# DLRM forward pass on one core: low pairs of odd half tiles by duos, high pairs by two rows, and the early stages laid out anew

## The chip, the core and the metric

The kernel runs on one core of a Trainium2 chip. The metric is device time in microseconds (us) of one launch, from runs without a profile; the kernel before takes 179.35 us (median of 3 runs, 179.18 to 179.45). Its engines are TensorE (PE, with weight loads shown apart as PEld), VectorE (DVE), ScalarE (ACT), GpSimd (POOL) and SyncE (SP). Each runs its own instruction list in order and waits on semaphores for the others.

## The reference

A batch of 512 rows goes through a recommendation model in fp32:

```python
def mlp(x, Ws, bs):                      # every layer ends in relu
    for W, b in zip(Ws, bs): x = relu(x @ W + b)
    return x
dense_out = mlp(dense, [bw0, bw1, bw2], ...)           # 13 -> 512 -> 256 -> 128
emb = emb_tables[arange(26)[None, :], sparse]          # 26 table rows of 128 for each batch row
features = concatenate([dense_out[:, None, :], emb], 1)  # 27 features of 128
inter = einsum('bnd,bmd->bnm', features, features)     # 27 x 27 products for each batch row
concat = concatenate([dense_out, inter[:, upper triangle]], -1)  # 128 + 351 columns
out = mlp(concat, [tw0, tw1, tw2, tw3, tw4], ...)      # 479 -> 1024 -> 1024 -> 512 -> 256 -> 1
```

## The kernel before

**Tiling.** The batch is four tiles (k) of 128 rows, and each tile two half tiles ("subs" s, 64 rows each): eight subs, even ones first in their tile. For each sub POOL issues 13 gathers (`emb`, line 412), each bringing two table rows for 64 batch rows. PE transposes them (stages `F`, s, j for j = 0 to 3, line 441) and ACT or DVE copies them to `FT` (`put_features`, line 613). Gathers go through a ring of 19 buffers.

**Pairs.** Stage `G` (line 464) multiplies, for each of 64 batch rows, the features by themselves: 64 small matmuls of 26 by 26 into a PSUM bank, four of them at a time in strips of 32 output partitions. Sub 1 alone is in `SPLIT`: its low pairs (`GL`, features below 14, which need only `F` 0 and 1) and its high pairs (`GH`) are two runs of 64 matmuls. fp32 matmuls show as two MATMUL records each, so a run of 64 is 128 records.

**From pairs to X.** `EL` (line 627, DVE and ACT half each) copies the low pairs to `low`; `EX` (line 642) copies the high ones straight into `X`. The low ones need other partitions, so five DMAs for each sub (`move_rows`, line 358, and `move_last`, line 363) move them from `low` into `X`. They are issued by SP, except that in subs 3, 5 and 7 ACT issues two of the five (stage `LM`). When all is there, stage `X` on DVE (lines 726 and 728) splits the sub's half of `X` into a high and a low fp32r part, `Xhi` and `Xlo`.

**Top layers.** `M`, k, layer, n, a, b (line 493) are products of one layer's blocks a to b for half n of its output: three matmuls of 512 columns for each block (hi by hi, hi by lo, lo by hi). `Z` on DVE takes the bank to `z`, `A` is the transposition back (PE line 515, then relu on ACT, line 820), `L` on DVE (line 754) the low part. `M3` (line 504) is the last product and `Y` the closing dot product. Block 0 of layer 0 is the dense output `D`; for tiles 1 to 3 it is computed ahead (`ZD`, line 565).

**Weights.** 17 pieces of the top weights are loaded by SP; ACT makes the high part (`C`, line 791), and DVE the low part (`W` with the help of PE, line 555, for the first 12 pieces, `R` for the others, line 691).

**Order.** `stages()` writes one list of stages by hand, and each engine walks the same list and does its part of each stage. So an instruction that waits holds all that stands behind it in the list on its engine.

Of the kernel before, what the change touches and what calls it, by code (L numbers as in the profile page):

```python
# [7 lines left out]
P = 128  # L8
# [21 lines left out]

FEATURES = 1 + NUM_SPARSE
SLOTS = 32

HIGH = 15
SETS_T = 3
LOW_ROWS = [14, 11, 8, 5]
LOW_J = [12, 9, 6, 3]
LAST_SLOT, LAST_ROWS = 16, 2
NLOW = HIGH - 1
LOW_MOVES = 5  # L40

SP_MOVES = 3

# [3 lines left out]
GCHUNK = GROUPS // 2  # L47
GBUFS = 2

# [5 lines left out]
SPLIT = (1,)  # L55
RING = 19
# [10 lines left out]
PIECE_LAYER = [0] * 4 + [1] * 8 + [3] + [2] * 4  # L67
# [8 lines left out]
def stages():  # L76
# [7 lines left out]
    def gram(kind, s):  # L84
        return [(kind, s, c) for c in range(2)]

    def zd(k, n):
        return [("ZD", k, n)]

    order = [("BT",), ("B0", 0), ("B0", 1), ("B0", 2), ("B0", 3), ("B1", 0, 0, 2), *cast(0), *w(0), ("B1", 0, 2, 4),  # L90
             *cast(1, 2), *w(1), ("G2", 0), ("B1", 1, 0, 2), *w(2), *cast(3), ("B1", 1, 2, 4), *w(3),
             *cast(4), ("G2", 1), ("F", 0, 0), *w(4), ("B2", 0, 1), *cast(5), ("F", 0, 1), *w(5), ("B2", 1, 2), *cast(6), ("BD",),
             ("D0", 0), *w(6), ("F", 0, 2), ("DS",), *cast(7), *w(7), ("F", 0, 3), *cast(8), *w(8), *gram("G", 0),
             *cast(9, 10), ("EL", 0), ("F", 1, 0), ("EX", 0, 0), ("EX", 0, 1), *w(9), ("D0", 1), ("F", 1, 1),
             *w(10), *cast(11), *gram("GL", 1), ("EL", 1), *w(11), *zd(1, 0), ("F", 1, 2), *zd(2, 0), ("F", 1, 3),
             ("X", 0), *zd(1, 1), *gram("GH", 1), *cast(12), ("EX", 1, 0), ("EX", 1, 1), *zd(3, 0),
             ("M", 0, 0, 0, 0, 1), ("M", 0, 0, 1, 0, 1), ("X", 1), *zd(2, 1), *zd(3, 1), *cast(13)]
    for k in range(TILES):
# [26 lines left out]

        more = k + 1 < TILES
        order += m(0, 0, 1, 4) + (f(0, 1) if k == 1 else []) + z(0, 0) + before(("A", k - 1, 2, 0), ("L", k - 1, 2, 0)) + m(0, 1, 1, 3)
        order += turn(0, 0) + m(0, 1, 3, 4) + lo(0, 0) + z(0, 1) + before(("M3", k - 1))
        if k == 0:
            order += f(0, 0) + f(0, 1) + w(12) + m(1, 0, 0, 2) + turn(0, 1) + cast(14) + lo(0, 1) + f(0, 2) + d(0) + w(13)  # L130
            order += m(1, 0, 2, 4) + cast(15) + f(0, 3) + w(14) + m(1, 1, 0, 1) + cast(16) + g("G", 0) + e("EL", 0)
            order += m(1, 1, 1, 4) + e("EX", 0, 0) + e("EX", 0, 1) + d(1) + w(15) + f(1, 0) + m(1, 0, 4, 7) + w(16)
# [65 lines left out]
def low_gram(s):  # L198

    kind = "GL" if s in SPLIT else "G"  # L200
    return G_JOB[kind, s], 1 + G_CHUNK[kind, s, 1]

# [684 lines left out]
```

## Time and profile before

| | |
|---|---|
| median of 3 runs | 179.35 us |
| profiled execution, its own time | 180.88 us |
| span of that execution | 178.8 us |
| PE busy | 160.0 us (89%), 1846 matmuls |
| ACT busy | 74.9 us (42%) |
| DVE busy | 91.3 us (51%) |
| POOL busy | 101.3 us (57%) |

The profile shows one execution; its times are counted from the start of the span. "Idle before" is time in which an engine did nothing, with the instruction that ended it; "issue" stands for time in which the engine waited for nothing that the profile shows. The granted clock is given as a share of full speed (2.4 GHz), where 0.50 is the lower level, 1.2 GHz. DMA-issuing instructions are not counted as busy, but they hold their queue's engine.

### The profile page before, as it was taken

The numbers are of one execution on the slowest core, as the hardware profiler recorded it, in microseconds if no ns is written. First come the engines' busy times: TensorE is split into PE (matmuls) and PEld (weight loads), VectorE is DVE, ScalarE is ACT, GpSimd is POOL, SyncE is SP. The second block draws the span as 40 slices with busy tenths as digits, with TensorE's granted clock in tenths as the row PEclk, the third lists the DMA queues.
The fourth block names the chain that finished last, engine by engine and source line by source line (L and its number), as shares of the span: only waits on it lengthen the run. The fifth ranks groups of instructions, "written<-read, shape, count | busy, mean of one in ns | idle before, by whom it ended". The sixth has DMA issues, their size and how long they took to land.

```text
span 178.8 us, 4614 instructions
## 1 busy us (share of the span) xinstructions
PE 160.0 (89%) x1846; PEld 124.3 (70%) x1846; DVE 91.3 (51%) x233; ACT 74.9 (42%) x170; POOL 101.3 (57%) x112
## 2 busy tenths in 40 slices
PE   0899958399699899975999999999999999999994
PEld 0445625167578687764797787889778887888983
DVE  3324786955445779465153634735363564432322
ACT  2666585756423764425032632632263361111100
POOL 4777777777777777777777777777772000000000
PEclk9999999859879999999699999999999999999999
DMA  3999999933821222223222322322231000000000
GB/s 81 318 379 390 389 329 294 339 86 62 291 59 47 44 58 54 55 56 60 50 56 50 64 55 54 63 50 57 50 66 34 4 7 4 0 0 0 4 0 0
DMA packets 9554, 18.14 MB, mean 101 GB/s; under 512 B 3863, under 2 KB 5143, under 8 KB 9406
## 3 DMA queue, kind: packets, MB, share of 16 engines
q1 hardware_dynamic: 5840, 10.98, 17.5%
q0 software_dynamic: 3328, 6.82, 17.0%
q8 instruction: 15, 0.25, 0.6%
q10 hardware_dynamic: 366, 0.05, 0.2%
q14 instruction: 5, 0.04, 0.1%
HBM read 17.60 MB, written 0.00 MB: 98 GB/s over the span
## 4 chain that ended last, share of the span: by engine, by line
PE 73%; POOL 10%; issue 8%; DMA 5%; DVE 3%; DVEq 0%
PE psO L493 47%; POOL emb L412 10%; PE psG L464 7%; PE psT L441 5%; PE psT L515 5%; DMA emb<-in_tables,rows 4%; PE psT L504 3%; PE psT L565 3%; PE psT L555 1%; DVE X L642 1%; DMA sp_idx<-in_sparse 1%; DVE z L748 0%; PE psT L582 0%; DVE low L627 0%; DVE psT L766 0%
## 5 line engine op out<-in xcount | busy, mean ns | idle before, releaser
L412 POOL DMA_INDIRECT emb<-in_tables,rows x104 | 100.1, 963 | 33.0 <-issue 30.2
L493 PE MATMUL psO<-whi,hhi 128*128 128x512 f32 (+1 forms) x104 | 41.7, 401 | 0.0
L493 PE MATMUL psO<-whi,hlo 128*128 128x512 f32 (+1 forms) x104 | 39.0, 375 | 0.0
L493 PE MATMUL psO<-wlo,hhi 128*128 128x512 f32 (+1 forms) x104 | 38.9, 374 | 0.0
L820 ACT ACTIVATE hhi<-psT 128x512 fp32r<-128x512 f32 (+1 forms) x21 | 12.1, 578 | 46.2 <-PE psT L515 46.2
L754 DVE SCALAR_TENSOR_TENSOR hlo<-psT,hhi 128x512 fp32r<-128x512 f32 (+1 forms) x21 | 14.0, 666 | 23.8 <-ACT hhi L820 23.7
L493 PEld LDWEIGHTS psO<-whi,hlo 128*128 128x128 f32 x104 | 19.6, 188 | 3.7
L493 PEld LDWEIGHTS psO<-whi,hhi 128*128 128x128 f32 x104 | 19.6, 189 | 3.3 <-issue 0.3
L493 PEld LDWEIGHTS psO<-wlo,hhi 128*128 128x128 f32 x104 | 19.7, 189 | 2.5
L613 ACT COPY FT<-psT 128x512 f32<-128x512 f32 x24 | 14.6, 626 | 16.0 <-PE psT L441 15.9
L684 DVE TENSOR_TENSOR wlo<-raw,psT 128x512 fp32r<-128x512 f32 x24 | 15.3, 683 | 10.8 <-PE psT L555 10.7
L642 ACT COPY X<-psG 16x32 f32<-16x32 f32 (+4 forms) x80 | 15.6, 219 | 8.9 <-issue 4.9
L464 PE MATMUL psG<-FT 128*26 128x26 f32 (+2 forms) x1152 | 15.2, 190 | 4.6 <-issue 3.4
L464 PEld LDWEIGHTS psG<-FT 128*26 128x26 f32 (+1 forms) x1152 | 12.6, 103 | 9.5 <-issue 7.4
L441 PE MATMUL psT<-ident,emb 128*128 128x128 f32 x104 | 16.6, 279 | 2.7 <-DMA emb<-in_tables,rows 2.7
L791 ACT CAST whi<-raw 128x1024 fp32r<-128x1024 f32 x17 | 17.3, 1045 | 1.4 <-DMA raw<-in_tw 1.4
L642 DVE COPY X<-psG 16x32 f32<-16x32 f32 (+4 forms) x80 | 15.7, 215 | 3.7 <-PE psG L464 2.6
L441 PEld LDWEIGHTS psT<-ident,emb 128*128 128x128 f32 x104 | 12.8, 143 | 6.2 <-issue 2.5
L627 ACT COPY low<-psG 14x224 f32<-14x224 f32 x16 | 8.8, 550 | 18.6 <-PE psG L464 18.5
L748 DVE TENSOR_TENSOR z<-psO,wide 128x512 f32<-128x512 f32 (+1 forms) x13 | 8.5, 651 | 15.1 <-PE psO L493 13.7
L627 DVE COPY low<-psG 14x224 f32<-14x224 f32 x16 | 8.8, 548 | 10.4 <-PE psG L464 10.2
L555 PE MATMUL psT<-whi,ident_r 128*128 128x512 f32 x24 | 11.9, 572 | 2.1 <-ACT whi L791 2.0
(78 smaller groups left out, 178.1 us busy)
## 6 DMA issues: line engine op xcount, KB each, us to landing
raw<-in_tw SPq DMA_DIRECT2D x17, 512.0 KB, 9.9
emb<-in_tables,rows POOLq DMA_INDIRECT x104, 3.0
wide<-in_wide_row SPq DMA_DIRECT2D x1, 1024.0 KB, 4.7
b<-in_bw SPq DMA_DIRECT2D x1, 512.0 KB, 3.5
b<-in_bw SPq DMA_DIRECT2D x1, 128.0 KB, 3.5
X<-low SPq DMA_DIRECT2D x8, 10.5 KB
X<-low SPq DMA_DIRECT2D x8, 8.2 KB
X<-low SPq DMA_DIRECT2D x8, 6.0 KB
```

The costliest lines, as they stand in the source:

```text
L412: nc.gpsimd.indirect_dma_start(out=emb[:, n % RING, :], out_offset=None, in_=tables, in_offset=bass.IndirectOffsetOnAxis(ap=rows[:, n:n + ...
L441: last = nc.tensor.transpose(ps[:, P * i:P * i + P], emb[:, n % RING, :], ident[:, :])
L464: last = nc.tensor.matmul(psG[m % GBUFS][32 * q:32 * q + rows, NUM_SPARSE * g + js.start:NUM_SPARSE * g + js.stop], features[:, 0:rows], f ...
L493: last = nc.tensor.matmul(ps, a, b, start=(t == first_kt(k, layer) and i == 0), stop=(last_t and i == 2))
L555: nc.tensor.matmul(ps[:, :], ident_r[:, :], whi[layer][:, t, BANK * n:BANK * n + BANK], start=True, stop=True).then_inc(full, 1)
L613: copy(FT[:, :, slot:slot + w], psT[n % TBUFS][:, 0:SUB * w].rearrange("p (f b) -> p b f", f=w)).then_inc(t_put[n % TBUFS], 1)
L627: last = copy(low[:, :, b::4], pairs(m, b)[0:NLOW, 0:NLOW])
L642: last = copy(at, pairs(m, b)[0:r, j + t0:j + t1])
L684: nc.vector.tensor_tensor(wlo[layer][:, t, at], raw[layer][:, t, at], psT[T_JOB[s] % TBUFS][:, :], ALU.subtract).then_inc(w_lo_made, 1)
L754: nc.vector.scalar_tensor_tensor(out=hlo[layer][:, at, :].rearrange("p a b -> p (a b)"), in0=psT[bank][:, 0:P * (at.stop - at.start)], sca ...
L791: nc.scalar.copy(whi[layer][:, t, :], raw[layer][:, t, :]).then_inc(w_hi_made, 1)
L820: nc.scalar.activation(hhi[layer][:, at, :].rearrange("p a b -> p (a b)"), psT[bank][:, 0:P * (at.stop - at.start)], ACT.Relu).then_inc(h_ ...
```

## The change

Six things change together.

1. `SPLIT` is now every odd sub (1, 3, 5, 7). Their low pairs come from a second copy of the features, `FTL`, in which two batch rows (r and r + 32) lie side by side with 16 slots each. One matmul gives the pairs of both (a duo): 32 matmuls of 32 by 28. Their high pairs take two neighbouring batch rows in one matmul: 32 matmuls of 58 by 24. ACT fills `FTL` with one more copy for each of `F` 0 and 1.
2. The even subs of tiles 1 to 3 keep 64 matmuls, in two runs of 32 (`GA` and `G`) with products between.
3. The moves: an even sub has six DMAs, all on SP; an odd one has six on SP and six on ACT (`LM` part 0: two, part 1: four), since each move is done for 32 rows apiece. `low` has a place for the even and one for the odd sub.
4. `X` is split in two places: block 0, then blocks 1 and 2; the product of block 1 waits for the first alone. `EX` has four copies for each 16 rows where it had five.
5. The start: the first four gathers' indices are made ahead of the other 100; pieces 12 to 16 and `wide` are loaded only behind the split of sub 1 (before: behind the bottom layers); piece order and the order of `W`, `ZD` and `F` stages are new.
6. The ring has 17 buffers. The copy of the identity is made before the dense input's parts on DVE.

```diff
-SPLIT = (1,)
-RING = 19
+SPLIT = tuple(range(1, SUBS, 2))
+RING = 17
...
+        if more:
...
+            order += first(*cast(14)) + g("GA", 0) + m(1, 1, 3, 4)
...
+                order += m(1, 0, 4, 6) + g("G", 0) + e("EL", 0) + m(1, 0, 6, 8) + e("EX", 0) + e("EA", 0) + d(1) + z(1, 0) + f(1, 0)
+            order += m(1, 1, 4, 5) + f(1, 1) + m(1, 1, 5, 6) + turn(1, 0)
+            order += g("GL", 1) + e("EL", 1) + lo(1, 0) + e("LM", 1, 0) + first(*cast(15)) + m(1, 1, 6, 8) + z(1, 1) + e("X", 0) + first(("R", 15, 0))
+            order += f(1, 2) + m(2, 0, 0, 2) + turn(1, 1) + e("LM", 1, 1) + f(1, 3) + lo(1, 1) + first(("R", 15, 1)) + m(2, 0, 2, 3)
+            order += g("GH", 1) + e("EX", 1) + e("EA", 1) + first(*cast(16)) + m(2, 0, 3, 8) + ahead(0) + e("X", 1) + z(2, 0) + first(*w(16))
...
-            sp.wait_ge(idx_step, 3)
-            sp.wait_ge(bottom_out, 8)
-            for p in range(EARLY_PIECES, PIECES):
-                load_piece(sp, p)
...
+                    sp.wait_ge(x_split, 2 * X_PARTS)
+                    for p in range(EARLY_PIECES, PIECES):
+                        load_piece(sp, p)
...
+                    for g in range(DUO_GROUPS):
+                        for q in range(4):
+                            both = FTL[:, 4 * g + q, :, :]
...
+                    for g in range(GROUPS):
+                        for h in range(2):
+                            both = FT[:, 4 * g + 2 * h:4 * g + 2 * h + 2, :]
...
+            if s[1] in SPLIT and s[2] < F_LOW:
+                wait_duos_free(eng, s[1])
+                first = min(w, SLOTS - slot)
+                copy(FTL[:, :, :, slot:slot + first],
+                     src.rearrange("p (f u r) -> p r u f", f=w, u=2)[:, :, :, 0:first]).then_inc(ftl_put, 1)
...
+                    for i, t in enumerate((slice(0, 1), slice(1, SETS_T))):
+                        nc.vector.tensor_copy(Xhi[:, t, half], X[:, t, half]).then_inc(x_hi_made, 1)
+                        dve.wait_ge(x_hi_made, X_PARTS * n + i + 1)
+                        nc.vector.tensor_tensor(Xlo[:, t, half], X[:, t, half], Xhi[:, t, half].bitcast(F32),
+                                                ALU.subtract).then_inc(x_split, 1)
...
+                    for u in range(2):
+                        if s[2] == 0:
+                            move_rows(act, s[1], 3, SLOTS * u, HALF * u, HALF * (u + 1), last_moved)
+                        else:
+                            move_last(act, s[1], SLOTS * u, HALF * u, HALF * (u + 1), last_moved)
```

On ACT, in tile 1, from the low pairs of sub 5 to its high pairs (`low`, `hhi` and `X` are written; `FT` is the features' copy), before:

```order
L613 COPY FT<-psT 128x64x8
L613 COPY FT<-psT 128x64x8
L820 ACTIVATE hhi<-psT 128x512
L613 COPY FT<-psT 128x64x8
L627 COPY low<-psG 14x224
L627 COPY low<-psG 14x224
L820 ACTIVATE hhi<-psT 128x512
L358 DMA X<-low 5x3x64
L363 DMA X<-low 2x2x64
L642 COPY X<-psG 16x2x16
```

and in the changed kernel:

```order
L684 COPY FTL<-psT 128x64x7
L686 COPY FT<-psT 128x64x8
L917 ACTIVATE hhi<-psT 128x512
L712 COPY low<-psG 32x224
L712 COPY low<-psG 32x224
L387 DMA X<-low 5x3x32
L387 DMA X<-low 5x3x32
L686 COPY FT<-psT 128x64x8
L917 ACTIVATE hhi<-psT 128x512
L394 DMA X<-low 1x2x32
L394 DMA X<-low 1x16x2
L394 DMA X<-low 1x2x32
```

A fourth such DMA and the eight copies to `X` follow. Two DMAs have become six, of which four stand directly ahead of the copies of the high pairs.

On PE, in tile 1, from the transposition of layer 1 to the low pairs of sub 5, in the changed kernel (before, sub 5 had one run of 64 matmuls of 26 by 26 here, one block of product later):

```order
L557 MATMUL psO<-whi,hhi 128x512 [waits w_lo_made,h_split]
L557 MATMUL psO<-wlo,hhi 128x512
L557 MATMUL psO<-whi,hlo 128x512
L579 MATMUL psT<-ident_r,z 128x128 [waits t_put0,z_put]
L579 MATMUL psT<-ident_r,z 128x128 x3
L506 MATMUL psG<-FTL 32x28 [waits g_taken_dve,g_taken_act,ft0_put,ftl_put]
L506 MATMUL psG<-FTL 32x28 x31
```

The duos now stand right behind the transposition and wait for the two `FTL` copies and for the `X` copies of the even sub.

On SP, ahead of and behind the moves of the first subs, before:

```order
L354 DMA raw<-in_tw 128x1024 x12
L354 DMA raw<-in_tw 128x4x256 [waits bottom_out,idx_step]
L354 DMA raw<-in_tw 128x2x512 x4
L358 DMA X<-low 14x3x64 [waits low_taken_act,low_taken_dve,ones_made]
L358 DMA X<-low 11x3x64
```

and in the changed kernel:

```order
L387 DMA X<-low 8x3x32 x2
L382 DMA raw<-in_tw 128x2x512 [waits x_split]
L382 DMA raw<-in_tw 128x2x512
L427 DMA wide<-in_wide_row 128x2048
L382 DMA raw<-in_tw 128x2x512 x2
L382 DMA raw<-in_tw 128x4x256
L387 DMA X<-low 14x3x64 [waits low_taken_act,low_taken_dve]
```

The five later pieces have moved from the load's start to behind the split of sub 1.

## Rows read from the trace of the kernel before

**Rows 1.** Waits of PE: engine, line, waited for: us in total, times, longest
```profile
PE psT L441 <- DMA emb<-in_tables,rows: 2.7, 3, 1.7
PE psO L493 <- issue: 2.1, 1, 2.1
```

**Rows 2.** Stretches: length, busy us by engine, granted clock, DMA share, GB/s
```profile
36.00:40.00 4.00, 3.88 (x134) 2.57 (x132) 2.43 (x5) 2.56 (x4) 3.09 (x4) 0.50 0.33 83
85.00:90.00 5.00, 4.85 (x19) 4.00 (x20) 0.94 (x3) 0.44 (x1) 3.78 (x5) 0.66 0.24 55
```

**Rows 3.** Chain that ended last, in order of time: start us, us, what
```profile
3.68 1.11 POOL emb L412
...
27.92 6.99 DMA emb<-in_tables,rows
...
44.74 1.75 issue
...
76.65 1.15 issue
...
85.15 3.88 PE psO L493 x9
...
118.65 2.06 PE psO L493 x9
...
140.35 0.11 PE psT L441
...
148.50 2.32 PE psO L493 x9
```

**Rows 4.** Timeline of PE: start us, us, instruction, count, idle before
```profile
28.64 1.84 PE L464 MATMUL psG<-FT 128*26 128x26 f32 x128 [0.31 <-DVE FT L613]
...
51.86 0.40 PE L493 MATMUL psO<-whi,Xhi 128*128 128x512 f32 x1
...
62.55 1.51 PE L464 MATMUL psG<-FT 128*26 128x26 f32 x128 [0.51 <-issue]
```

**Rows 5.** Timeline of ACT and DVE at the end of tile 0
```profile
79.56 1.69 ACTq L358 DMA_DIRECT2D X<-low  x1
81.29 0.72 ACTq L363 DMA_DIRECT2D X<-low  x1
...
82.13 2.03 ACT L642 COPY X<-psG 16x32 f32<-16x32 f32 x10 [2.65 <-issue]
...
84.36 0.29 DVE L726 CAST Xhi<-X 128x192 fp32r<-128x192 f32 x1 [0.91 <-ACT X L642]
```

**Rows 6.** Timelines of ACT, SP's queue and DVE in tile 1
```profile
99.99 1.10 ACT L627 COPY low<-psG 14x224 f32<-14x224 f32 x2 [3.15 <-PE psG L464]
...
114.03 0.70 ACTq L363 DMA_DIRECT2D X<-low  x1
...
113.17 2.51 SPq L358 DMA_DIRECT2D X<-low  x3
...
117.47 0.29 DVE L726 CAST Xhi<-X 128x192 fp32r<-128x192 f32 x1 [1.04 <-DMA X<-low]
```

**Rows 7.** Page, costliest groups: busy, mean ns, idle before
```profile
L412 POOL DMA_INDIRECT emb<-in_tables,rows x104 | 100.1, 963 | 33.0 <-issue 30.2
...
L613 ACT COPY FT<-psT 128x512 f32<-128x512 f32 x24 | 14.6, 626 | 16.0 <-PE psT L441 15.9
...
L791 ACT CAST whi<-raw 128x1024 fp32r<-128x1024 f32 x17 | 17.3, 1045 | 1.4 <-DMA raw<-in_tw 1.4
```

**Rows 8.** Groups by form, same columns
```profile
L642 ACT COPY X<-psG 21x48 f32<-21x48 f32 x16 | 3.8, 238 | 0.2
```

**Rows 9.** Stretches of the pair matmuls alone: length, PE busy, PEld busy, clock
```profile
97.53:99.52 1.99, 1.83 (x128) 1.41 (x128) 1.00 0.20 41
...
141.15:142.40 1.25, 1.22 (x128) 1.12 (x128) 1.00 0.06 13
```

**Rows 10.** DMA issues: line, engine, count, median us to landing
```profile
emb<-in_tables,rows POOLq DMA_INDIRECT x104, 3.0
```

More of the change, by code:

```diff
@@ L84, in gram @@
     def gram(kind, s):
-        return [(kind, s, c) for c in range(2)]
+        return [(kind, s)]
     def zd(k, n):
@@ L124, in before, with first, ahead @@
             return list(stages) if k > 0 else []
+        def first(*stages):
+            return list(stages) if k == 0 else []
+        def ahead(j):
+            return [("F", 2 * k + 4, j)] if k + 2 < TILES else []
         more = k + 1 < TILES
-        order += m(0, 0, 1, 4) + (f(0, 1) if k == 1 else []) + z(0, 0) + before(("A", k - 1, 2, 0), ("L", k - 1, 2, 0)) + m(0, 1, 1, 3)
+        order += m(0, 0, 1, 4) + z(0, 0) + first(*w(11)) + before(("A", k - 1, 2, 0), ("L", k - 1, 2, 0)) + m(0, 1, 1, 3)
@@ L230, in dlrm @@
         Xlo = sb("Xlo", [P, SETS_T, P], F32R)
-        low = sb("low", [NLOW, NLOW, SUB], F32)
+        low = sb("low", [LOW_AT[0] + NLOW, NLOW, SUB], F32)
         z = sb("z", [P, 2, BANK], F32)
-        hhi = [sb(f"hhi{n}", [P, (8, 8, 4)[n], P], F32R) for n in range(3)]
-        hlo = [sb(f"hlo{n}", [P, (8, 8, 4)[n], P], F32R) for n in range(3)]
+        hhi = [sb(f"hhi{n}", [P, 8, P], F32R) for n in range(2)]
+        hlo = [sb(f"hlo{n}", [P, 8, P], F32R) for n in range(2)]
+        with ExitStack() as ahead:
+            FTL = sb("FTL", [P, HALF, 2, SLOTS], F32, ahead)
+        hhi.append(sb("hhi2", [P, 4, P], F32R))
+        hlo.append(sb("hlo2", [P, 4, P], F32R))
         with ExitStack() as arriving:
@@ L298, in dlrm @@
         g_taken_act = sem("g_taken_act")
-        low_moved = sem("low_moved")
+        low_moved = [sem(f"low_moved{n}") for n in range(2)]
+        last_moved = sem("last_moved")
         x_hi_made = sem("x_hi_made")
@@ L469, in product @@
+                if not ahead:
+                    last.then_inc(g_full, 1)
             def product(s):
@@ new lines, in put_features, with pairs, wait_moved @@
+            copy(FT[:, :, slot:slot + w], src.rearrange("p (f b) -> p b f", f=w)).then_inc(t_put[n % TBUFS], 1)
+        def pairs(kind, s, b, j0, j1):
+            m = G_JOB[kind, s]
+            js = PART[kind]
+            width = js.stop - js.start
+            n = 1 if kind == "G" else 2
+            bank = psG[m % GBUFS][32 * b:32 * b + 32, 0:GROUPS * n * width]
+            return bank.rearrange("p (g u j) -> p u j g", u=n, j=width)[:, b % n, j0 - js.start:j1 - js.start]
+        def wait_moved(eng, s):
+            by_sp, by_act = low_moves(s)
+            eng.wait_ge(low_moved[s % 2], 16 * by_sp)
+            if s % 2:
+                eng.wait_ge(last_moved, 16 * by_act)
@@ L628, in take_low, with take_high @@
             last.then_inc(low_taken, 1)
[L630 to L631 removed]
+        def take_high(copy, eng, s, batches, g_taken):
+            kind, made = high_gram(s)
             eng.wait_ge(g_full, made)
@@ L847, in row_order @@
                 place(t, 32 * q + 32 - LOW_ROWS[q] + i, i, LOW_J[q] + t)
-    for t in range(2):
-        for i in range(1 + t):
-            place(t, LAST_SLOT + i, i, 1 + t)
+    for t, (i, j) in enumerate(((0, 1), (0, 2), (1, 2))):
+        place(t, LAST_SLOT, i, j)
     assert not pair
```

273 lines of the change are left out of this document (148 added, 125 removed).

## The prediction

> **What bounds the kernel now.** I read the page first: PE is busy 160.0 of 178.8 us, so the end moves only if PE's work shrinks or its idle time does. PE's work hardly changes: the same products, transpositions and weight copies, and pair matmuls that take some 1.5 us for a half tile either way. So the question is where PE stands still, and the waits of PE and the chain in order of time answer it. PE waits 2.7 us for gathers [rows 1] that land while the later weight pieces fill the DMA engines (one takes 6.99 us [rows 3], the median is 3.0 [rows 10]). Twice it stops in the middle of a run of pair matmuls for nothing that the profile shows: 1.75 us at 44.74 and 1.15 us at 76.65 [rows 3]. At 62.04 it waits 0.51 us for DVE, which has weight parts queued ahead of a feature copy [rows 4]. At the end of tile 0 it waits 2.1 us for `X` [rows 1]: ACT issues two DMAs (1.69 and 0.72 us), only then copies its high pairs (82.13 to 84.16), and DVE splits `X` behind it at 84.36 [rows 5]. Beyond 85.15 the chain is PE alone, with no wait to be seen: tile 1's first `X` product starts at 85.15, tile 2's at 118.65, tile 3's at 148.50 [rows 3]. Then the granted clock: it reads 0.50 in 36 to 40 and 0.66 in 85 to 90 [rows 2], each time just behind idle time. In 85.15 to 89.03 nine matmuls of products take 3.88 us where nine take 2.06 later [rows 3]: about 1.6 us lost of it, since the last one is quick again.
>
> So the room is all ahead of 89 us; behind that the change can add waits but has little to take.
>
> **Term A, up to the first `X` product of tile 0.** Before: 51.86 [rows 4]. PE starts some 0.9 us later, as the indices in two parts and the identity's copy (each DVE instruction about 0.2 us) stand ahead of the dense input's parts; ACT's first weight cast, which waited for its DMA, takes half of that up, and about 0.35 us stays. But the first pair run (28.64 [rows 4]) no longer stands behind pieces 7 and 8 and their wait of 1.6 us for ACT's cast: by my count of what PE and ACT have ahead of it, it starts at 25.4 and ends at 27.3. From there ACT's list is dense, and it is the path: 0.4 for the start of the low copies (they start at 99.99, 0.4 behind the run's end), low pairs 1.1 [rows 6], cast 1.0, `FTL` and `FT` 1.25 [rows 7], high pairs 8 by 0.238 = 1.9 [rows 8], `FTL` and `FT` 1.25, cast 1.0, low pairs 1.1, two DMA issues 2.5 (ACT's first took 1.69, the next is taken at 0.8 [rows 5]), `zD` 0.6, `FT` 0.6, four DMA issues at 0.70 [rows 6] = 2.8, high pairs 1.9: 17.4, so 44.7; the split's first part adds 0.5. First `X` product at 45.2. PE has less than this to do and stands still for some 4 us of it. Gathers don't delay it: number 26, the last of sub 1, starts at 3.68 + 25 by 1.25 = 34.9 (963 ns and 0.30 idle each [rows 3, 7]) and lands 3.0 later, since pieces 12 to 16 are no longer on the way then. What PE had done before by 51.86 and now still has ahead is one piece (0.5) and three `ZD` (2.1). A = 45.2 + 2.6 - 51.86 = -4.1.
>
> The bounds: were ACT's six DMA issues 0.4 each and the first not dear, A would be about -6; were gathers late as before (6.99 against 3.0), -1.
>
> **Term B, the rest of tile 0.** The wait of 0.51 goes, as DVE has no weight parts ahead of the copy. The whole-row run of sub 2 is two runs of 32 with a product between, that of sub 3 is duos (32) and high pairs (32): each is half as many instructions in a row, and the stop of 1.15 goes with them. The end of the tile: PE reaches the end of the high pairs, has 15 matmuls (3.45) and four transpositions (0.44) to do, so needs `X` 3.9 later. ACT has relu 0.6, four issues 2.8 and the copies 1.9 behind the transposition that ends 1.8 ahead of this, with piece 15's cast (1.0) earlier in its list pushing all by 0.7; with the split 0.45 that makes a wait of 1.0 where 2.1 stood. New is 0.35 at layer 2's first block: its `hlo` stands behind the low pairs on DVE. B = -0.5 - 1.15 - 1.1 + 0.35 = -2.4.
>
> **Term C, the clock behind it.** With 1.0 instead of 2.1 idle, I take the clock to stay up (at 76.65 it did with 1.15 idle: the products behind run at full pace), so C = -1.6; its other end is 0.
>
> **Term D, tiles 1 and 2.** Here the change costs. Behind the even sub's run ACT has: 0.4 to start, low pairs 1.1, high pairs 1.9, `FTL` 0.6, `FT` 0.6, `FTL` 0.6 = 5.2 until the duos may start; DVE has 0.4 + 1.1 + 1.9 + 0.5 + `z` 0.7 = 4.6 until the transposition ahead of them may. PE has only 1.4 + 0.44 + 0.7 + 0.44 + 0.7 = 3.7 until the transposition and 4.1 until the duos: a wait of 1.1. Before, no `FTL` copies were made and layer 1's half was longer, so nothing waited. Then 0.3 at layer 2's first block, and at the tile's end 0.4 in tile 1 and 0.85 in tile 2, which has no transpositions of a later sub as cover. Low moves are not later than ACT: SP needs 0.84 for each [rows 6], six are 5.0, and the last lands 1.8 behind its issue (115.7 to 117.47 [rows 6]), 8.3 behind the duos' end, where PE needs `X` at 9.4. The pair runs themselves: a whole-row run took 1.99 in tile 1, and the quickest 1.25 [rows 9]; two halves at that pace are 1.3 to 1.4, duos and high pairs 0.75 each. Tile 1: +1.8 waits, -0.6 and -0.3 runs = +0.9. Tile 2: +2.25, -0.6, and +0.3 as its odd run was the quick one = +1.95. D = +2.9. Tile 3 has no pairs and is the same.
>
> Instruction supply is where I weigh a rule. The stops inside the runs [rows 3, 9] are what halves would end; a run of 128 records takes 1.25 or 1.99 for the same work. The Trainium skill (Runtime: NRT & Kernel Launch, Instruction fetch mechanics) says that PE's instructions come in blocks ahead of need and that this is mostly hidden. By it the stops are no matter of run length and B and D lose 1.15 + 1.2 of gain.
>
> The other is the price of issuing a DMA: 0.70 us on ACT, 0.84 on SP [rows 6]. The Trainium skill (DMA: Bandwidth & Descriptors, Anatomy of one DMA) puts the sequencer's dispatch at about 50 ns. By it ACT's six issues would be 0.3 instead of 4.5 and the waits at the tiles' ends would go, some 2.2 less. The rows decide against it.
>
> **Sum.** -4.1 - 2.4 - 1.6 + 2.9 = -5.2. On the span: 173.6; on the profiled execution's own 180.88: 175.7. That one is 1.5 above the median of the runs, so the forecast is 179.35 - 5.2 = 174.1 us (I write 174.0, as the first gather starts 0.1 to 0.2 earlier).
>
> **The rivals.**
> - *No new waits on PE.* ACT's issues are quicker or copies start sooner, D is -1.2 instead of +2.9: about 170. Then gathers come near: the last starts at 3.68 + 103 by 1.25 = 132.4 and lands at 135.4, against its use at 140.35 [rows 3]; the use is now some 3 us of work later in PE's list, so a gain up to 8 is free, and more is not to be had. For it: PE's cover is only 0.4 to 1.1 short at each place. Against: four engines' lists would all have to be at their best. Time 170.5.
> - *The early gain is small.* Gathers or the first DMAs are late, the clock stays low through 30 to 48, or the stops within runs appear elsewhere: A = -1, C = 0, stops stay at 1.15: 179.35 - 1 - 1.25 + 2.9 = 180.0 at the worst, and half of it 177. For it: the clock was at 0.50 here before, and PE idles here again.
> - *Waits that drop the clock (slower).* The mechanism: ACT's four issues ahead of the high pairs. If each takes nearer 1.2 than 0.7 (ACT's first took 1.69), the waits at the ends of tiles 0, 1 and 2 are 2 to 3 us each, and behind each the clock falls as at 85.15 and costs 1.6 more: 3 by (2.0 + 1.6) = +10.8, less what D and C had already (+2.3): 174.0 + 8.5 = 182.5. It decides from a wait between 1.15 (clock stayed) and 1.75 (clock fell). Against: the five later ACT issues of this trace took 0.70 to 0.83.
> - *The rule on instruction fetch:* the stops don't depend on run length: 174.0 + 2.3 = 176.3.
>
> **Chances.** Forecast 0.50; no new waits 0.17; fetch rule 0.10; small early gain 0.14 (of it 0.03 within no change and 0.02 above); clock and issues 0.09. A measurement of this kernel tells 0.2% (0.36 us) from no change. Faster 0.86, the same 0.03, slower 0.11. The likeliest case's own range is 172 to 176; the range that should hold 8 in 10 is 170.4 to 178.0.
>
> **What would show it.** First `X` product of tile 0 at 44 to 47; no stop inside a pair run; the first `X` products of tiles 1, 2 and 3 near 78, 111 and 143 on the span; in tiles 1 and 2 a wait of about 1 us at the transposition or the duos, its releaser DVE `z` or ACT `FTL`; at each tile's end 0.4 to 1 us for `X`, released by ACT. Wrong would be the forecast if the `X` copies of ACT start together with DVE's (then the issues are cheap), or if granted clock is under 0.9 behind 50 us.

## The result: slower by 1.5% where 3% faster was forecast

The changed kernel takes 182.41 us (181.07 to 184.44), the kernel before beside it 179.26 us (178.83 to 179.45): the ratio is 1.015, with an interval from 1.009 to 1.022. Medians and ranges are of all executions; the ratios leave out those over 1.5% above the fastest of their kernel, such as the 184.44 here, at a granted clock of 0.963. The profiled execution of the changed kernel takes 181.94 us, its span is 180.1, its granted clock 0.99.

The kernel before was profiled twice, and neither execution stands at its median. The one that the prediction read takes 180.88 us at a clock of 0.962. The second ("before, again") takes 177.30 us, span 175.2, at 0.989; that is less than any of the 58 executions of this kernel timed beside the runs below (177.60 to 181.37, median 178.95). So a distance from "before, again" overstates the loss by some 1.6 us, and the first one understates it by as much.

The page of the changed kernel, its span, busy times and the clock in 40 slices:

```profile
span 180.1 us, 4406 instructions
...
PE 161.2 (89%) x1718; PEld 125.6 (70%) x1718; DVE 94.1 (52%) x241; ACT 79.3 (44%) x162; POOL 101.2 (56%) x112
...
PEclk9999999789999999999999999999999999999999
```

PE has fewer records than before and is busy 1.2 us longer than in the first profile, whose products ran in part at half the clock, and 5.5 us longer than in "before, again" (155.7). Its waits, to be held against [rows 1]:

```profile
PE psT L579 <- DVE z L843: 1.7, 2, 1.0
PE psO L557 <- issue: 1.6, 3, 0.7
PE psT L477 <- DMA emb<-in_tables,rows: 1.6, 2, 0.9
PE psG L506 <- ACT FTL L684: 1.4, 1, 1.4
PE psO L557 <- DVE Xlo L823: 1.1, 1, 1.1
```

The wait of 2.1 at the end of tile 0 and three of 2.7 together for gathers have become shorter ones of several kinds. The chain in order of time shows where the beginning of each tile lies (answers [rows 3, 4]):

```profile
40.21 1.50 PE psG L517 x48
41.72 0.45 issue
...
46.49 2.33 PE psO L557 x9
...
75.23 2.08 PE psG L517 x64
...
81.39 2.24 PE psO L557 x9
...
116.31 0.37 issue
116.69 2.32 PE psO L557 x9
```

Where the time went, by the first `X` product of each tile (us on the span; tile 3's is the first product of `Xhi` there):

| kernel | tile 0 | tile 1 | tile 2 | tile 3 | span |
|---|---|---|---|---|---|
| before, profiled first | 51.86 | 85.15 | 118.4 | 148.5 | 178.8 |
| before, again | 49.65 | 83.18 | 114.9 | 144.9 | 175.2 |
| changed | 46.49 | 81.34 | 116.7 | 149.7 | 180.1 |

(The chain above counts a step from the end of the one before it, so that tile 1 stands at 81.39 there.) Against "before, again" the changed kernel is 3.2 ahead at tile 0, 1.8 ahead at tile 1, 1.8 behind at tile 2, 4.8 behind at tile 3, and tile 3 is the same. Tiles 1 and 2 cost 3.6 and 3.1 us more; they had been priced at 0.9 and 1.95 more.

The sum of PE's steps (start of one record to the start of the next) in tile 2, changed against "before, again": pair runs 3.9 against 3.0, one wait of 0.98 that was not there, and 1.2 for four more transpositions of gathered rows and slower restarts (the first products and transpositions behind a change of work): 3.1. Tile 1: pair runs 4.8 against 3.8, waits of 0.75, 0.69 and 0.37, and 0.8 of restarts.

The runs of pairs and the copies behind them, in tile 1 and in tile 2, on the changed kernel's timeline:

```profile
102.88 0.66 PE L579 MATMUL psT<-ident_r,z 128*128 128x128 f32 x4 [0.75 <-DVE z L843]
...
103.47 1.38 PE L506 MATMUL psG<-FTL 128*32 128x28 f32 x64
...
105.60 1.11 ACT L712 COPY low<-psG 32x224 f32<-32x224 f32 x2 [1.16 <-PE psG L506]
...
109.70 2.78 ACTq L394 DMA_DIRECT2D X<-low  x4
...
110.35 1.89 PE L517 MATMUL psG<-FT 128*58 128x24 f32 x64
...
113.92 0.48 ACT L729 COPY X<-psG 17x48 f32<-17x48 f32 x2 [3.68 <-remote]
...
138.78 0.79 PE L506 MATMUL psG<-FTL 128*32 128x28 f32 x64
...
144.34 1.89 PE L517 MATMUL psG<-FT 128*58 128x24 f32 x64
...
146.28 0.72 DVE L729 COPY X<-psG 17x48 f32<-17x48 f32 x3 [1.31 <-issue]
```

Three things are to be seen. The high pairs (L517) take 1.89 us in both tiles where the duos (L506), as many records, take 0.79 in tile 2. The duos take 1.38 in tile 1, where gathers run, and 0.79 in tile 2, where they are over (the last is issued at 134.09); in tile 0, though, they took 0.77 with gathers running. And behind the high pairs of tile 1 the copies start at 113.92, 1.7 us behind the run's end at 112.24, though ACT's four issues ended at 112.48 and DVE had nothing to do; in tile 2 they start 0.05 behind it. PE had gone on with products by then: the next starts at 112.17. The ends of PE's matmuls are modelled in a profile; the semaphore's own record, 113.90, stands beside the copies' start.

### The profile page after: what moved, and what is told of

The parts are those of the page before. It is cut to its first block, busy times and chain, and to the rows that moved or that the text cites. A ratio compares the mean times of both kernels' runs of the same rounds, so it can differ in the third digit from the quotient of the medians.

```text
span 180.1 us, 4406 instructions
## 1 busy us (share of the span) xinstructions
PE 161.2 (89%) x1718; PEld 125.6 (70%) x1718; DVE 94.1 (52%) x241; ACT 79.3 (44%) x162; POOL 101.2 (56%) x112
## 4 chain that ended last, share of the span: by engine, by line
PE 67%; POOL 7%; issue 6%; DVE 6%; ACT 6%; DMA 4%; ACTq 2%; DVEq 0%
PE psO L557 43%; POOL emb L448 7%; PE psT L579 5%; PE psG L517 5%; PE psG L527 4%; PE psT L477 4%; PE psT L568 3%; DMA emb<-in_tables,rows 3%; DVE X L729 3%; ACTq L387 2%; PE psG L506 2%; ACT low L712 1%; PE psT L627 1%; ACT whi L886 1%; DMA sp_idx<-in_sparse 1%
## 5 line engine op out<-in xcount | busy, mean ns | idle before, releaser
L557 PE MATMUL psO<-whi,hhi 128*128 128x512 f32 (+1 forms) x104 | 42.6, 410 | 1.3 <-issue 1.2
L686 ACT COPY FT<-psT 128x512 f32<-128x512 f32 x24 | 15.8, 665 | 13.8 <-PE psT L477 11.9
L729 ACT COPY X<-psG 17x48 f32<-17x48 f32 (+1 forms) x64 | 15.2, 237 | 13.5 <-PE psG L517 6.8
L729 DVE COPY X<-psG 17x48 f32<-17x48 f32 (+1 forms) x64 | 15.0, 235 | 9.6 <-PE psG L517 4.4
L477 PE MATMUL psT<-ident_r,emb 128*128 128x128 f32 x104 | 17.0, 276 | 1.9 <-DMA emb<-in_tables,rows 1.6
L477 PEld LDWEIGHTS psT<-ident_r,emb 128*128 128x128 f32 x104 | 13.2, 142 | 6.9 <-issue 1.9
L579 PE MATMUL psT<-ident_r,z 128*128 128x128 f32 x80 | 12.4, 275 | 1.7 <-DVE z L843 1.7
L579 PEld LDWEIGHTS psT<-ident_r,z 128*128 128x128 f32 x80 | 9.6, 140 | 5.1 <-DVE z L843 3.0
L557 PE MATMUL psO<-whi,Xhi 128*128 128x512 f32 x24 | 10.3, 428 | 1.5 <-DVE Xlo L823 1.1
L715 ACT COPY low<-psG 14x224 f32<-14x224 f32 x8 | 4.4, 550 | 13.5 <-PE psG L527 13.5
```

Of the source, the lines that this page charges most:

```text
L477: last = nc.tensor.transpose(ps[:, P * i:P * i + P], emb[:, n % RING, :], ident[:, :])
L557: last = nc.tensor.matmul(ps, a, b, start=(t == first_kt(k, layer) and i == 0), stop=(last_t and i == 2))
L579: last = nc.tensor.transpose(ps[:, P * i:P * i + P], src[:, P * i:P * i + P], ident[:, :])
L686: copy(FT[:, :, slot:slot + w], src.rearrange("p (f b) -> p b f", f=w)).then_inc(t_put[n % TBUFS], 1)
L729: last = copy(at, pairs(kind, s, b, j, j + SETS_T)[0:r])
```

## Experiments

Each is timed beside the kernel before on the same chip; the ratio is to it.

### The kernel before once more, and the old tiles 1 and 2

`before_again` is the kernel before, unchanged.

> The kernel before, unchanged, to have an execution of it that stands at its median. Theory C0 (the clock's fall behind 85 us was the profiled execution's own, not the kernel's): span near 177.3, nine matmuls behind the first X product of tile 1 take about 2.1 us, granted clock 1.00 in 85 to 90. Rival: the fall belongs to the kernel: span near 178.8 and again 3.9 us for the nine.

Measured: 178.78 us, ratio 1.000 [0.996, 1.004]. At the end of tile 0 PE waits as it did, but the clock doesn't fall:

```profile
73.52 1.19 PE L464 MATMUL psG<-FT 128*26 128x26 f32 x92
75.65 0.50 PE L464 MATMUL psG<-FT 128*26 128x26 f32 x36 [0.94 <-issue]
83.18 0.47 PE L493 MATMUL psO<-whi,Xhi 128*128 128x512 f32 x1 [2.24 <-issue]
```

The stop in the run (0.94) is at the same record as before; nine products behind the wait take 2.32 us, not 3.88. So the fall of the clock that term C priced at 1.6 us comes in some executions and not in others. Of the 58 executions, the six with a clock of 0.99 took 178.25 us in the mean, the 21 at 0.962 or less 179.93. The median one, 178.95, can hold some 0.7 us of it by these means, an estimate, and not 1.6.

`old_tiles12` is the changed kernel with the old order, the old form of the odd half tiles and their three moves each by SP and ACT in tiles 1 and 2.

```diff
-SPLIT = tuple(range(1, SUBS, 2))
+SPLIT = (1, 3)
...
+        if more and k > 0:
+            order += f(0, 2) + f(0, 3) + m(1, 0, 0, 2) + turn(0, 1) + lo(0, 1) + [("Y", k - 1)] + m(1, 0, 2, 4)
+            order += g("G", 0) + e("EL", 0) + m(1, 1, 0, 4) + e("EX", 0) + e("EA", 0) + d(1) + f(1, 0) + f(1, 1)
...
```

> The changed kernel with tiles 1 and 2 in the order of before: even and odd half tiles by whole-row runs there (subs 5 and 7 no longer split), five moves with two on ACT; beginning and tile 0 stay as changed. Theory L (the loss is made in tiles 1 and 2, the beginning gains): from the first X product of tile 1 to that of tile 3 some 62 us instead of 68.3, the whole near 176. Rival E (the new beginning costs too): still above 179.

Measured: 178.1 us, ratio 0.993 [0.989, 0.997]: the only kernel that computes all and is faster than before. Its tiles begin at 46.7, 81.6, 114.9 and 146.1. The new beginning is a gain; the loss is made in tiles 1 and 2. The gain is smaller than its lead, and the traces show one reason: PE now waits for gathers in tiles 1 and 2, 1.3 us in three waits, the longest here, which "before, again" does not do there. GpSimd starts its last gather at 134.45 us in this kernel and at 133.52 in that one, so the gathers come no sooner while PE does.

```profile
98.59 0.33 PE L489 MATMUL psT<-ident_r,emb 128*128 128x128 f32 x1 [0.58 <-DMA emb<-in_tables,rows]
```

### Instruction supply

`gh_single` computes the high pairs of the odd half tiles by single rows (26 by 12, twice as many matmuls), `no_duos` the low pairs too (15 by 14), with the whole-row moves of before.

```diff
-                elif kind == "GH":
-                    w = 2 * (js.stop - js.start)
-                    n = ROW + NUM_SPARSE
...
-            n = 1 if kind == "G" else 2
+            n = 1 if kind in ("G", "GH") else 2
```

> The changed kernel with the high pairs of odd half tiles by one batch row each: 64 matmuls of 26 by 12 instead of 32 of 58 by 24. Theory P (PE's time in these runs is the loss): a run falls from 1.85 to at most 1.3 us and the whole by 1.5 to 3 us. Theory Q (the queues of ACT and DVE set the pace at these places): the run falls, but the wait for X behind it grows by as much, and the whole moves by under 0.5 us.

> Odd half tiles split as in the change, but both their runs by one batch row each (64 matmuls of 15 by 14, and 64 of 26 by 12), without the FTL copies, and with moves of all 64 rows: three on SP, three on ACT. Theory Q: ACT gets 1.2 us back ahead of the duos and 2.1 us ahead of the high pairs, the waits of 0.7 to 1.0 at the transposition and those at the tiles' ends go, the whole falls by 4 to 6 us. Theory P: by 1.5 to 3 us as with the high pairs alone, since the low run of 128 records is as long as that of duos or longer.

Measured: 192.9 us, 1.080 [1.072, 1.088], and 190.4 us, 1.065 [1.058, 1.071]. Both expectations are far off. Against the changed kernel's span `gh_single` is 8.5 us longer, of which stops inside its runs explain 5.0, and `no_duos` 7.1, which its stops (7.2) cover. PE's waits, first `gh_single`, then `no_duos`:

```profile
PE psG L516 <- issue: 5.0, 8, 1.8
```

```profile
PE psG L506 <- issue: 7.2, 7, 2.2
```

and one such stop in each, on their timelines:

```profile
150.93 1.96 PE L516 MATMUL psG<-FT 128*26 128x12 f32 x127
154.72 0.17 PE L516 MATMUL psG<-FT 128*26 128x12 f32 x1 [1.84 <-issue]
```

```profile
69.25 1.71 PE L506 MATMUL psG<-FT 128*15 128x14 f32 x114
72.93 0.28 PE L506 MATMUL psG<-FT 128*15 128x14 f32 x14 [1.97 <-issue]
```

Numbering PE's records (matmuls, weight loads, its few other instructions) from the start, the longest stops fall at records 962 and 1730 in both traces of the kernel before, at 962, 1730 and 4290 in `no_duos`, at 3778 in `gh_single`: always 194 above a multiple of 256. The page of the profile lists 14 to 16 packets of the instruction queue of about 16 KB each for 3656 to 4168 records, some 260 records a packet. A whole-row run has 256 records, so each one uses up a packet's worth in 1.1 to 1.9 us. That made a theory: the long stops stand where one packet ends and the next has not come. Such a place is not enough: in "before, again" nine of them lie inside pair runs; the six that lie 11 to 173 records behind their run's start have no stop, the two long stops stand 184 and 225 behind it, and one of 0.3 us stands 249 behind it. In the changed kernel, whose split and halved runs have half the records, all such places lie 109 records or fewer behind their run's start. Two kernels move that place by putting tiny matmuls ahead of PE's first work.

```diff
+            pe.wait_ge(ident_made, 2)
+            for _ in range(64):
+                nc.tensor.matmul(psO[0:26, 1, 0:26], ident[:, 0:26], ident[:, 0:26], start=True, stop=True)
```

> Kernel before with 64 tiny matmuls (128 records of matmul and weight load) put ahead of PE's first work, where PE waits 4.9 us for the dense input anyway. Theory S, the stops inside pair runs lie where PE's instruction stream passes a limit of a fetched block: in every kernel so far the long stops fell at record 962 + a multiple of 256 (962, 1730; 3778 and 4290 in the kernels with more matmuls). Then the two stops (1.4 to 1.7 us at record 962, 0.9 to 1.3 at 1730) leave the places of the work where they were; with the 128 new records, any long stop stands again at 194 more than a multiple of 256, in another place of the work; the time moves by -2.5 to +1 us. Rival, the stops belong to what the work does there (gathers, weights arriving, copies): they stay in the same two runs of pairs and the time is the same within 0.4.

> Changed kernel with the same 64 tiny matmuls ahead of PE's first work. Theory S: the limits of the fetched blocks move by half a block; the small stops near record 706 go (0.5 us) and others may appear, in all -1 to +2 us. If the changed kernel's loss were a matter of where the limits fall, it would change by 2 us or more; by theory W it stays a loss: 180.5 to 184.

Measured: 180.22 us, 1.006 [1.002, 1.010], and 184.14 us, 1.019 [1.008, 1.029]. The expectation had a mistake: such a matmul makes four records, not two, so 64 of them are 256 records and move nothing. The stops of the kernel before stayed in the same two runs, at records 1218 and 1986, which both theories allow. The profiled execution of the changed kernel with them, 187.41 us, is not read. The third run has 32 of them, half a packet.

> Kernel before with 32 tiny fp32 matmuls (128 records) ahead of PE's first work. The 64 of the run before turned out to be 256 records, a whole block of fetched instructions, so that the limits of the blocks stayed where they were in the work, and the stops too (records 1218 and 1986, again 194 above a multiple of 256). Theory S: with half a block the two long stops leave their places in the work (the middle of the runs of sub 1 and sub 3), and a long stop, if there is one, stands again at 194 above a multiple of 256; the psG issue waits (2.9 us in 3) fall under 1.0, the time by 0.5 to 2 us against the kernel before. Rival, place in the work: the stops stay in the two runs, now at records 1090 and 1858, and the time is the same.

Measured: 180.69 us, 1.010 [1.004, 1.016]. The run of sub 3, which had stopped in all four other traces of that order:

```profile
74.01 1.83 PE L464 MATMUL psG<-FT 128*26 128x26 f32 x128
...
82.97 0.76 PE L493 MATMUL psO<-whi,Xhi 128*128 128x512 f32 x1 [2.37 <-issue]
...
111.29 0.39 PE L493 MATMUL psO<-whi,hhi 128*128 128x512 f32 x1 [2.13 <-issue]
```

It is in one piece, and the long stop in sub 1's run is gone too (waits of psG for issue 0.5 us in all, 2.9 in the run with 64). The last line is the other half of it: a stop of 2.13 us that no other trace of this order has, right behind the pair run of sub 5, although the `z` that this product waits for was made at 108.19. It stands at record 2754, again 194 above a multiple of 256. So the theory holds for where the long stops stand, and the stop has not gone but moved.

That is why the time did not fall. In tile 0 the missing stop was a gain: from the start of sub 3's run to the `X` product behind it 8.96 us, where "before, again" takes 9.66. Tile 1 then takes 35.1 instead of 31.75: 2.1 of it is the moved stop, and 1.4 the clock, which fell in this execution (nine products in 3.74 us). The changed kernel has no stop over 0.5 us inside a pair run, so long stops do not explain its loss. It was not run with half a packet ahead. Why short stops of 0.2 to 0.6 us remain in the runs is open.

### Width of the strips, gathers, and issues beside the run

`gh_narrow` cuts the weights of the high-pair matmuls to 32 columns, in four strips. Half of the high pairs are not computed.

```diff
-                                psG[m % GBUFS][64 * h:64 * h + n, w * g:w * (g + 1)],
-                                both.rearrange("p b f -> p (b f)")[:, 0:n], both[:, :, 1 + js.start:1 + js.stop],
+                                psG[m % GBUFS][64 * h + 32 * (g % 2):64 * h + 32 * (g % 2) + ROW, w * g:w * (g + 1)],
+                                both.rearrange("p b f -> p (b f)")[:, 0:ROW], both[:, :, 1 + js.start:1 + js.stop],
```

> Changed kernel, with the weights of each high-pair matmul of the odd half tiles cut from 58 columns to 32 (still 64 matmuls of 24 moving columns, but written to all four strips of 32 partitions instead of two of 64; half of the high pairs aren't computed). Theory W, the width of the weights and strip sets the pace: the runs go from 1.9 us to 0.8 like the duos' (64 records in 0.77), g_full comes earlier too, and the kernel takes 180.5 or less (four runs by 1.1 less what the wait for X keeps: -2 to -3.5). Rival Q, something around the run (fetched instructions, the gathers) holds it: the runs stay at 1.9 and the time is that of the changed kernel within 0.5 us.

Measured: 183.4 us, 1.022 [1.013, 1.032], so not faster than the changed kernel. First to last record, the run of tile 2 takes 0.56 us where it took 1.68, as theory W has it; but in tile 1 it takes 1.20, with stops, and the copies start 2.8 us behind its last record instead of 1.9 (from here on such a delay is counted from the start of the run's last record, 0.2 ahead of its end). W is right on the run and wrong on the time. Width and number of strips change together here, so which of the two it is stays open.

`no_last` drops ACT's four issues for the last low row, which is then missing from `X`; `last_by_sp` gives them to SP.

```diff
-                        else:
-                            move_last(act, s[1], SLOTS * u, HALF * u, HALF * (u + 1), last_moved)
```

> Changed kernel without ACT's four DMAs of the last low row of each odd half tile (that row of X isn't made). Theory: the late start of the high copies is the late signal behind the high-pair run, not ACT's issues (they end 1.4 us before the copies start in tile 1): in tiles 1 and 2 nothing or at most 0.3 us each is won, in the beginning up to 1.5 us (there four issues stand on ACT's dense list), in all -0.5 to -2. Rival I, the issues are the price of the change: -1 or more in each of the three tiles, in all -4 to -6, and the time falls below the kernel before's.

> Changed kernel with the four DMAs of the last low row of each odd half tile issued by SP, behind its own six, instead of by ACT. Theory I, what costs is that ACT issues: ACT's high copies start earlier, 1 to 3 us less. Theory J, the count of issues beside the run and their end decide: SP has ten in a row by 0.75 to 0.94 us, so the last ends some 8.5 us behind the low copies and lands 1.8 later, 10.3, where X is wanted 9 to 10 behind: the gain at the signal is given back as a wait for X by DMA, within 1.5 us of the changed kernel.

Measured: 179.08 us, 1.002 [0.999, 1.005], and 183.72 us, 1.026 [1.018, 1.035]. Without the four DMAs 3.3 us go, more than the theory's 0.5 to 2 and less than the rival's 4 to 6. The profiled executions tell where: 1.3 us ahead of tile 0's first `X` product, 1.5 in tile 1, and nothing in tile 2. The copies of tile 1 start 1.0 behind the last record. With the same four issued by SP nothing is won, and in tile 1 the copies start 1.8 behind. So there it isn't that ACT issues them; it is that there are so many DMAs beside the run. In tile 0 the same move to SP takes the delay from 1.5 to 0.5, so this reading does not hold for every run.

`no_late_gathers` and `before_no_late` leave the gathers of half tiles 4 to 7 out of the two kernels; `narrow_no_late` also has the narrow weights.

```diff
-            for n in range(SUBS * PAIRS):
+            for n in range(4 * PAIRS):
...
-                    pe.wait_ge(gathered[n % RING], 16 * (n // RING + 1))
+                    if n < 4 * PAIRS:
+                        pe.wait_ge(gathered[n % RING], 16 * (n // RING + 1))
```

> Changed kernel with the gathers of half tiles 4 to 7 left out (GpSimd ends near 69 us; PE transposes what lies in the buffers). Theory G, in tile 1 as in tile 2 now, where the gathers are over, the signal behind a run of pairs comes 0.05 to 0.5 us after its last record instead of 0.8 (duos) and 1.7 to 1.9 (high pairs), so the X copies start at once; the high-pair runs themselves stay at 1.7 to 1.9; the time falls by 1 to 3 us. Rival I, ACT's and SP's DMA issues that stand beside the run make the signal late by themselves (leaving ACT's four out took 3.3 us off): the signal stays 1.5 us late in tile 1 and the time falls by less than 1.

> Kernel before with the gathers of half tiles 4 to 7 left out, as in the changed kernel's run, which fell by 3.8 us. Theory G: the gathers lengthen any run of pairs and make its signal late. In the kernel before the whole-row run of tile 1 then goes from 1.65 to 1.1 us and its signal from 0.5 to 0.25, but nothing of it is on the path, so that the time falls by 0.5 to 1.5 us only: the changed kernel suffers more from the gathers, and even without them it stays behind by 1 to 3 us (wide high-pair strips, and the waits of my term D). Rival: the kernel before falls by 3.5 us or more too, and the gathers don't tell the two kernels apart.

> Changed kernel without the gathers of half tiles 4 to 7 and with the high pairs' weights cut to 32 columns (half of the high pairs not computed). Theory W and G together: in tiles 1 and 2 a high-pair run takes 0.56 us instead of 1.68, without a stop, and its signal comes within 0.5; each of the two tiles gets 0.7 to 1.1 shorter than the 33.2 and 33.0 of the run without the gathers alone, the time 176.3 to 177.3 (178.6 there). Rival: what ACT has ahead of the X copies decides and the tiles stay at 33.

Measured: 178.6 us, 0.997 [0.993, 1.000]; 177.91 us (175.55 to 177.99), 0.990 [0.980, 0.999]; 176.77 us, 0.986 [0.981, 0.992]. The stretches of the duos and of the high pairs in tile 1 of `no_late_gathers`, and the same in the changed kernel (length, PE busy, PEld busy, DVE, ACT, POOL, clock, DMA share, GB/s):

```profile
102.09:102.85 0.76, 0.76 (x66) 0.72 (x65) 0.00 (x0) 0.76 (x2) 0.00 (x0) 1.00 0.02 5
107.98:109.87 1.89, 1.89 (x65) 1.85 (x65) 0.49 (x1) 0.00 (x0) 0.00 (x0) 1.00 0.08 13
```

```profile
103.47:104.85 1.38, 1.30 (x66) 0.96 (x65) 0.00 (x0) 0.97 (x2) 1.08 (x2) 1.00 0.23 62
110.35:112.24 1.89, 1.89 (x66) 1.86 (x65) 0.61 (x1) 0.00 (x0) 1.57 (x2) 1.00 0.32 56
```

At full clock in both. In tile 1 the gathers add 0.6 us to the duos, nothing to the wide high pairs. Leaving them out takes away GpSimd's work and the transfers at once (62 to 5 GB/s), and no run separates the two. And DVE's copies follow at once, although ACT and SP still issue their DMAs; ACT's start at 110.79, behind its own four issues:

```profile
107.21 3.47 ACTq L394 DMA_DIRECT2D X<-low  x4
...
109.91 1.22 DVE L730 COPY X<-psG 17x48 f32<-17x48 f32 x5 [1.44 <-issue]
```

So in tile 1 the late signal comes with both: gathers, and many issues beside the run. Leaving out the gathers takes it from 1.9 to 0.25, leaving out four of ten issues takes it to 1.0. It may be one thing with the short stops: in the trace of `whole_even` below the same run holds them and lasts 3.64 us, and its copies start 3.68 behind its start, where they start 3.57 behind it in the changed kernel. The whole-row runs of the kernel before in tile 1 get shorter as well, to the 1.29 of this row, from 1.99 [rows 9]:

```profile
96.61 1.29 PE L465 MATMUL psG<-FT 128*26 128x26 f32 x128
```

The changed kernel gets 1.9% shorter without the gathers and the kernel before 1.0% (its interval reaches from 0.1 to 2.0%, so that the difference is likely and not certain). Without them the two are 0.7% apart (0.997 to 0.990). With narrow weights on top the changed kernel is 1% quicker again: both high-pair runs are short there, and tile 1 and 2 take 32.4 and 32.2 us instead of 33.3 and 33.0. So in kernels without the late gathers the width costs 1%; with them, narrow weights alone won nothing. These kernels leave work out, and their times say what that work costs beside the rest, not what a whole kernel could reach.

### The even half tiles

`whole_even` undoes the halves; `odd_whole` keeps them and has the odd half tiles of tiles 1 and 2 as before.

```diff
-            order += first(*cast(14)) + g("GA", 0) + m(1, 1, 3, 4)
+            order += first(*cast(14)) + m(1, 1, 3, 4)
```

> Changed kernel with the even half tiles' runs of pairs whole again (no product between two halves). My prediction had 0.6 us a tile for the halves in tiles 1 and 2: then this takes 1 to 2 us more than the changed kernel, 183.5 or more. Rival, the halves win nothing there, as a whole run costs only its records: within 0.7 us of the changed kernel.

> Changed kernel up to the end of tile 0; in tiles 1 and 2 the even half tile as in the changed kernel (two halves with products between) and the odd half tile as in the kernel before (whole-row run, three moves by SP and three by ACT). If the loss sits in duos and wide high pairs, this is at the level of the kernel with both half tiles in the old order (178.1) within 0.8. If the halves of the even half tile lose too, it is above 179.3; if my 0.6 us a tile for them is right, it is 177.3 or less and the fastest so far.

Measured: 183.16 us, 1.023 [1.017, 1.029], and 183.02 us, 1.022 [1.017, 1.028]. The first is 0.7% behind the changed kernel, with overlapping intervals: whether the halves win is not settled. The second was a surprise: with the old form of the odd half tile the time is no better. Its trace shows why:

```profile
98.99 1.12 ACT L728 COPY low<-psG 14x224 f32<-14x224 f32 x2 [5.86 <-PE psG L540]
...
103.16 0.66 PE L592 MATMUL psT<-ident_r,z 128*128 128x128 f32 x4 [0.92 <-DVE z L856]
...
106.33 0.45 DVE L834 CAST Xhi<-X 128x64 fp32r<-128x64 f32 x1 [3.23 <-DMA X<-low]
...
108.39 1.71 PE L540 MATMUL psG<-FT 128*26 128x26 f32 x128 [2.26 <-issue]
```

The even half tile's copies start 17.4 us behind the tile's first `X` product (81.6), where they start 13.0 behind it in "before, again" and 12.8 in `old_tiles12`: the new order puts the run's second half six blocks of product (4.2 us) later. So `z` is late, and PE waits 0.9 at the transposition. The moves of the low rows start later too, and here DVE has the split of the even half ahead of the last feature copy in its list, as in the kernel before: it waits 3.23 us for those rows' DMA, the feature copy ends at 108.29, and PE waits 2.3 at the odd run. The clock falls behind that (its products take 0.43 instead of 0.23 from 110 to 113). The changed kernel has the same late copies (98.62, 17.3 behind) and the first of these waits, but not the second: its duos need only the first features, and its split stands behind them in the list and waits for nothing.

So `odd_whole` adds a wait of its own and does not clear the duos and wide high pairs. The opposite mixture, the even half tile as before with duos and high pairs behind it, was not run; how the 4.3 us between the changed kernel and `old_tiles12` divide between form and order stays open.

## Why the prediction was wrong

- **Term A** (-4.1): direction right, size 1.3 too much. The first `X` product of tile 0 came at 46.49, inside the 44 to 47 named, not at 45.2; with the 2.6 still ahead A is -2.8. ACT's list was the path only up to its last issue, which ended at 41.52; then ACT stood still until the high-pair run of sub 1, which began at 40.21 and took 3.08 with a stop of 0.45 (1.75 in [rows 3]), was over, and its copies began at 43.57. Against "before, again" (49.65) only -0.6 is left.
- **Term B** (-2.4): -1.0. There is no wait for `X` at the end of tile 0, where I had 1.0; the one of 1.1 on `Xlo` in the list of waits is the beginning's:

```profile
46.49 0.50 PE L557 MATMUL psO<-whi,Xhi 128*128 128x512 f32 x1 [1.14 <-DVE Xlo L823]
...
75.23 2.08 PE L517 MATMUL psG<-FT 128*58 128x24 f32 x64 [0.24 <-DVE FT L686]
...
81.34 0.47 PE L557 MATMUL psO<-whi,Xhi 128*128 128x512 f32 x1
```

  What took the gain back is PE's own time: the high pairs took 2.08, not 0.75, their signal came 1.3 late, and waits of 0.55 and 0.24 came ahead of them. The stop of 1.15 did go, and `shift32_before` shows 0.7 us as the worth of such a stop in this tile.
- **Term C** (-1.6): the mechanism was right, the clock stayed up; the base was not. The fall stood in the one execution that I read, which was 1.5 above the median, and I took all of the 1.6 off the median, which can hold some 0.7 of it. My bound for it, a wait between 1.15 and 1.75, does not hold either: the clock fell behind a wait of 2.06 in the first execution and not behind one of 2.24 in the second.
- **Term D** (+2.9): this is the step that turned the forecast round. The waits of tile 1 were priced right (1.8 said; 0.75, 0.69 and 0.37 measured), those of tile 2 too high (2.25 against 0.98). What failed is "duos and high pairs 0.75 each": the duos took 1.38 in tile 1 and 0.79 in tile 2, the high pairs 1.89 in both, 3.0 us more than the 3.0 priced. I had priced a matmul of 58 columns of weights from rows of 26 [rows 9], by count of records. Then the restarts and additional transpositions, a term that I had left at nothing (0.8 and 1.2). In all +6.7.
- The rivals: the one on the slower side said 182.5, and 182.41 was measured, but that is luck. ACT's issues don't take 1.2 each (2.78 for four), PE does not wait 2 to 3 us at any tile's end, and there is no fall of the clock behind 37 us. It did name the right instructions: dropping these four DMAs gives 3.3 us back, some of it in the beginning and some in tile 1.
- The sign that I had named for cheap issues, ACT's and DVE's copies to `X` starting together, did appear (43.57, 78.58, 113.92). It meant something else: both waited for PE's run or its late signal, when ACT's issues were over.
- **The price of an issue** was right by the rows: four on ACT take 2.78 us, 0.70 each, while SP takes 0.95 each beside them (3.79 for four at 108.64). The 50 ns that I quoted were never a rival to this: the Trainium skill (DMA: Bandwidth & Descriptors, Anatomy of one DMA — SWDGE (gpsimd) path) states them for a DMA that GpSimd issues, and these are issued by ACT and SP.
- **The rule on instruction fetch** (the Trainium skill, Runtime: NRT & Kernel Launch, Instruction fetch mechanics): its blocks of 256 instructions fit what is seen here (long stops a multiple of 256 records apart). "Mostly hidden" holds for most block ends and not for all in pair runs, of which `no_duos` shows 7.2 us of stops. The result that I gave for it, 176.3, rested on stops that run length doesn't change; the changed kernel, with its shorter runs, has no long one, so that rival fell too.

The sum of the terms as measured against the first profiled execution, -2.8 - 1.0 - 1.6 + 6.7, is 1.3, which is the span's 180.1 less 178.8. Between the medians lie 3.15: the profiled execution of the kernel before stood 1.6 above its median of 179.26, that of the changed kernel 0.5 below its own.

## What to carry to other kernels

Price a matmul form that the trace doesn't have by the width of its weights as well as by its count, with an upper bound from work of that width; the same 64 records took 1.68 us with 58 columns in two strips and 0.56 with 32 in four. A stop that hangs on a place in the instruction stream moves when instructions are put ahead of it: it gave 0.7 us in one tile and took 2.1 in the next, so look for it in the whole trace before counting it as won. Before taking a clock loss off a forecast, see how often other executions of the kernel have it, and do not take the fastest execution for the usual one. When a consumer's copies start late, ask how far its producer was moved in the program, as `odd_whole` shows; and a lead in the beginning is worth no more than the engine with a fixed pace, here the gathers, lets through.

## What the runs showed of the hardware that was not expected

- Runs of 64 matmuls of 26 by 26 took 1.29 us each in all four runs behind the end of the gathers in `before_no_late`, and 1.8 to 2.1 in tile 1 and in the first run of tile 2 in the kernel before, beside them. Not every run is lengthened: the duos took 0.77 in tile 0 beside gathers.
- A semaphore that PE sets at the end of such a run was recorded 1.7 us behind the run's end, and seen by ACT and DVE then, while PE was already in products; gathers and ten DMA issues went on beside it. Without the gathers DVE's copies start 0.05 behind the end. What in the chip holds it back was not found.
- The longest stops of PE stood 194 records above a multiple of 256 in its stream, in kernels whose programs differ ahead of them; with 128 records more ahead they were gone from two runs, and a stop of 2.13 us stood at record 2754, again such a place.
- A wait of 2.24 us did not drop the clock in one execution; waits of 2.06, 2.37 and 2.26 did in others.
